# A graph transformer on one core: odd steps do values and output ahead of scores, weight loads are issued two steps ahead of their splits, and the softmax factor takes fewer operations

**Trace summary.** How to read it: one execution, slowest core, us unless ns; L and a number is a source line. 1 busy time by engine, 2 the same in 40 slices (tenths; PEclk the granted TensorE clock), 3 DMA queues, 4 the chain that set the end, 5 groups by cost and what they waited for, 6 DMA issues and landing times.

```text
span 1850.0 us, 30086 instructions
## 1 busy us (share of the span) xinstructions
PE 1627.1 (88%) x9608; PEld 915.0 (49%) x9609; DVE 1177.5 (64%) x2562; ACT 831.8 (45%) x1118; POOL 714.0 (39%) x614
## 2 busy tenths in 40 slices
PE   0899998995799998899999979999998999999887
PEld 0244443442345565554556545455555454556553
DVE  7787878874746557655575675556556564654664
ACT  2311111112555556445565554465555445555542
POOL 4002111112444456415354462544446344444642
PEclk7899999998799999999999999999998999999998
DMA  5000000000447788202796650177667104768721
GB/s 173 23 1 0 0 0 0 0 0 13 153 94 138 133 150 151 78 1 61 135 165 114 134 130 7 29 137 145 113 122 147 52 1 96 143 117 136 130 76 50
DMA packets 450852, 155.00 MB, mean 84 GB/s; under 512 B 423312, under 2 KB 434314, under 8 KB 450710
## 3 DMA queue, kind: packets, MB, share of 16 engines
q1 hardware_dynamic: 449746, 151.76, 40.8%
q10 hardware_dynamic: 964, 1.51, 0.3%
HBM read 43.18 MB, written 5.18 MB: 26 GB/s over the span
## 4 chain that ended last, share of the span: by engine, by line
PE 50%; issue 9%; DVE 6%; ACT 5%; DMA 2%; SPq 1%; POOL 1%; DVEq 0%; ACTq 0%; POOLq 0%
PE ps L1511 8%; PE ps L64 5%; PE psB L1491 5%; PE ps L66 5%; PE ps L65 5%; PE psA L64 3%; PE psA L65 3%; PE psA L66 3%; PE psB L64 2%; PE psB L66 2%; PE psB L65 2%; PE psA L1491 2%; ACT pr L1127 2%; PE ps L1525 1%; DVE oT L1311 1%
## 5 line engine op out<-in xcount | busy, mean ns | idle before, releaser
L1008 POOL TENSOR_TENSOR p<-pr,p 128x1280 f16<-128x1280 f32 x160 | 420.2, 2626 | 467.6 <-ACT p L1134 447.8
L393 DVE TENSOR_SCALAR oh_src<-iota,ids 128x1250 f16<-128x1250 f16 x352 | 191.4, 544 | 70.2 <-PE p_cnt L573 33.3
L573 PE MATMUL p_cnt<-oh_src,oh_dst 128*128 128x512 f16 (+1 forms) x1056 | 210.3, 343 | 27.4 <-DVE oh_dst L395 27.3
L1134 ACT ACTIVATE p<-pr 128x1280 f16<-128x1280 f32 x160 | 203.0, 1269 | 8.0 <-DMA pT<-p 0.2
L1511 PE MATMUL ps<-pT,v 128*128 128x256 f16 (+3 forms) x1600 | 190.2, 276 | 0.0
L1511 PEld LDWEIGHTS ps<-pT,v 128*128 128x128 f16 (+1 forms) x1600 | 159.7, 100 | 37.0 <-issue 4.4
L1289 DVE CUSTOM_DVE_ANT_0 psB<-psB,edges 128x1250 f32<-128x1250 f32 (+1 forms) x80 | 117.3, 1467 | 91.3 <-PE psB L1491 91.1
L1127 ACT ACTIVATE pr<-psA,small 128x1250 f32<-128x1250 f32 x80 | 104.1, 1302 | 152.1 <-DVE small L1289 152.1
L573 PEld LDWEIGHTS p_cnt<-oh_src,oh_dst 128*128 128x128 f16 x1056 | 86.9, 98 | 148.0 <-DVE oh_dst L395 87.8
L1127 ACT ACTIVATE pr<-psB,small 128x1250 f32<-128x1250 f32 (+1 forms) x80 | 103.9, 1299 | 99.4 <-DVE small L1289 99.4
L1289 DVE CUSTOM_DVE_ANT_0 psA<-psA,edges 128x1250 f32<-128x1250 f32 x80 | 116.9, 1461 | 45.0 <-PE psA L1491 44.6
(11 more groups left out here) (259 smaller groups left out, 3485.7 us busy)
## 6 DMA issues: line engine op xcount, KB each, us to landing
wstage<-in_m_w SPq DMA_DIRECT2D x16, 512.0 KB
pT<-p SPq DMA_TRANSPOSE x320, 3.5
wstage<-in_w_cond SPq DMA_DIRECT2D x8, 512.0 KB
pT<-in_wv SPq DMA_DIRECT2D x32, 128.0 KB, 2.4
pT<-in_wo SPq DMA_DIRECT2D x32, 128.0 KB, 2.6
wstage<-in_wq SPq DMA_DIRECT2D x6, 512.0 KB
wstage<-in_wk SPq DMA_DIRECT2D x6, 512.0 KB
x_scratch<-x SPq DMA_DIRECT2D x1, 2560.0 KB, 8.8
```

The lines of the kernel that those rows point to most:

```text
L393: dve.tensor_scalar(oh_src[:, slot, :], iota[:], ids[:, 0, bass.ds(i * SLOTS + slot, 1)], None, ALU.is_equal)
L573: last = pe.matmul(p_cnt[:, a:b], oh_dst[:, slot, :], oh_src[:, slot, a:b], start=False, stop=False)
L1008: pool.tensor_tensor(p16[:, n % 2, 1, :], pr[:, n % 2, :], p16[:, n % 2, 0, :], ALU.subtract).then_inc(p16_lo, 1)
L1134: act.activation(p16[:, n % 2, 0, :], pr[:, n % 2, :], ACT.Copy).then_inc(p16_hi, 1)
```

**Old kernel.**

| | before |
|---|---|
| median of 3 runs | 1850.66 us (1848.3 to 1853.25) |
| profiled execution | 1851.82 us, span 1850.0 us, mean granted clock 0.97 |
| PE busy | 1627.1 us (88%) |
| PE weight loads busy (overlap PE) | 915.0 us (49%) |
| DVE busy | 1177.5 us (64%) |
| ACT busy | 831.8 us (45%) |
| POOL busy | 714.0 us (39%) |
| DMA, mean share of 16 engines in 1220 to 1410 us | 0.78 |

**Computes.**

```python
for i in range(NUM_BLOCKS):                                   # 4
    y = _cond_layer_norm(x, cond, s1_w[i], s1_b[i], b1_w[i], b1_b[i])
    y = _sparse_attention(y, src, dst, wq[i], bq[i], wk[i], bk[i], wv[i], bv[i], wo[i], bo[i])
    x = x + y
    y = _cond_layer_norm(x, cond, s2_w[i], s2_b[i], b2_w[i], b2_b[i])
    y = jax.nn.relu(y @ m_w1[i] + m_b1[i]) @ m_w2[i] + m_b2[i]
    x = x + y
...
# _sparse_attention, 4 heads of 128
scores = jnp.einsum('ehd,ehd->eh', q[src], k[dst])
ex = jnp.exp(scores - smax[src])
attn = ex / denom[src]
out = jax.ops.segment_sum(attn[:, :, None] * v[dst], src, num_segments=N)
return out.reshape(N, D) @ wo + bo
```

**Patch.** On odd steps PE does the low values and the output ahead of the scores, and DVE the addition to x and the split of `oT` ahead of the mask; on even steps the order stays (scores, output, high values). The high split of a staged weight is two steps behind its issue and the low split three, and the loads are spaced four steps apart for the most part. The softmax factor is formed for a pair of tiles by one reciprocal, then one fused operation for each tile; the constant OS goes from 4 to 1/256 and w_o is scaled by 8 instead of 32. The second norm's tiles `xn` and `yn` go from `pr` to `qk`, `hid` from `qk` to `p16`, the first tick of the second norm comes one step earlier, and two up products stand ahead of the down products.

```diff
-OS = 4.0
+WO = 8.0
+OS = 1.0 / 256
...
-LOADS_STEP = {1: "m20", 4: "m21", 7: "m10", 10: "m11", 13: "cond2"}
-LOADS_NEXT = {16: "cond1", 19: "bv", 30: "q0", 33: "q1", 36: "k0", 39: "k1"}
+LOADS_STEP = {1: "m20", 5: "m21", 9: "m10", 13: "m11", 17: "cond2"}
+LOADS_NEXT = {21: "cond1", 25: "bv", 31: "q0", 35: "q1", 39: "k0", 41: "k1"}
+HIGH_AT = {k: 45 if k == 41 else k + 2 for k in {**LOADS_STEP, **LOADS_NEXT}}
+LOW_AT = {k: 45 if k == 41 else k + 3 for k in {**LOADS_STEP, **LOADS_NEXT}}
...
-TICKS_DRAIN = {41: (0, 1), 42: (2,), 43: (3,), 44: (4,), 45: (5,)}
+TICKS_DRAIN = {40: (0,), 41: (1,), 42: (2,), 43: (3,), 44: (4,), 45: (5,)}
+UPS_AHEAD = 2
...
-            seq.append(("up", (c + 1) * KD))
+            seq += [("up", (c + 1) * KD + j) for j in range(UPS_AHEAD)]
...
-        xn = [pr[:, i, 0:D] for i in range(2)]
-        yn = [pr[:, i, D:2 * D] for i in range(2)]
+        qk_f32 = qk[:].rearrange("p a b c -> p (a b c)").bitcast(F32)
+        xn_of = {False: [pr[:, i, 0:D] for i in range(2)],
+                 True: [qk_f32[:, i * 2 * D:i * 2 * D + D] for i in range(2)]}
...
     (ACT body)
+                    values(b, n)
+                    if n < STEPS and n in high:
+                        split(names[i], loads_before(b) + i)
+                        i += 1
                     if n < STEPS:
                         exponential(b, n)
-                    values(b, n)
                     if n < STEPS:
                         rows_high(b, n)
...
     (DVE softmax factor)
-                m = small[0:rows(n % NT), n % 8, :]
-                dve.wait_ge(exp_done, b * STEPS + n + 1)
-                dve.reciprocal(m[:, 2:3], m[:, 1:2])
-                dve.tensor_scalar(m[:, 3:4], m[:, 0:1], -NOEDGE / KAPPA / 8, OS / WS, ALU.is_lt, ALU.mult).then_inc(inv_done, 1)
+                pair = small[:, n % 8:n % 8 + 2, :]
+                dve.wait_ge(exp_done, b * STEPS + n + 2)
+                dve.reciprocal(pair[:, :, 2:3], pair[:, :, 1:2]).then_inc(inv_done, 1)
...
-                dve.tensor_scalar(m[:, 3:4], m[:, 3:4], m[:, 2:3], None, ALU.mult).then_inc(out_scaled, 1)
+                for i in range(2):
+                    m = small[0:rows((n + i) % NT), (n + i) % 8, :]
+                    dve.tensor_scalar(m[:, 3:4], m[:, 0:1], -NOEDGE / KAPPA / 8, m[:, 2:3], ALU.is_lt,
+                                      ALU.mult).then_inc(out_scaled, 1)
...
     (DVE body)
+                    if n % 2:
+                        output(b, n)
+                        values(b, n)
                     if n < STEPS:
                         mask(b, n)
-                    if 2 <= n < STEPS + 2:
-                        scale(b, n - 2)
-                    if 1 <= n <= STEPS:
-                        inverse(b, n - 1)
+                    if n % 2 and 3 <= n <= STEPS + 1:
+                        inverse(b, n - 3)
                     v_jobs(b, V_STEPS.get(n, ()))
-                    output(b, n)
-                    values(b, n)
+                    if n % 2 == 0:
+                        output(b, n)
...
     (PE body)
+                    if n % 2:
+                        values_low(b, n)
+                        output(b, n)
                     if boundary:
                         project(b, n // NT)
                         output(b, n)
...
-                    if not boundary:
+                    if n % 2 == 0 and not boundary:
                         output(b, n)
...
+                    second_half(b, drain_ticks(n), last)
+                    if n % 2 == 0 and not boundary:
                         values_high(b, n)
-                    values_low(b, n)
...
-                    second_half(b, drain_ticks(n), last)
```

More of the change, by code:

```diff
@@ L738, in mlp_sequence @@
         if c < 2:
-            seq += [("up", (c + 1) * KD + j) for j in range(1, KD)]
+            seq += [("up", (c + 1) * KD + j) for j in range(UPS_AHEAD, KD)]
     if not last:
@@ L811, in transformer @@
         rstd = sb("rstd_b", [P, NT, 4], F32)
-        xn = [pr[:, i, 0:D] for i in range(2)]
-        yn = [pr[:, i, D:2 * D] for i in range(2)]
+        qk_f32 = qk[:].rearrange("p a b c -> p (a b c)").bitcast(F32)
+        xn_of = {False: [pr[:, i, 0:D] for i in range(2)],
+                 True: [qk_f32[:, i * 2 * D:i * 2 * D + D] for i in range(2)]}
+        yn_of = {False: [pr[:, i, D:2 * D] for i in range(2)],
+                 True: [qk_f32[:, i * 2 * D + D:(i + 1) * 2 * D] for i in range(2)]}
         pTv = [pT[:, :, i, :].rearrange("p a (t c) -> p a t c", t=NT) for i in range(2)]
@@ L818, in transformer @@
         x_in = wide.rearrange("p (t d) -> p t d", t=NT)
-        hid = qk[:].rearrange("p a b c -> p (a b c)").bitcast(F32)[:, 0:2 * 512].rearrange("p (a c) -> p a c", a=2)
+        hid = p16[:].rearrange("p a b c -> p (a b c)").bitcast(F32)[:, 0:2 * 512].rearrange("p (a c) -> p a c", a=2)
         psA, psB, ps6, ps7 = ps("psA", 3 * 512), ps("psB", 3 * 512), ps("ps6", 512), ps("ps7", 512)
@@ L871, in scale_of, with late_scale @@
             return 1.0 if name[0:2] in ("co", "bv") else WS
+        def late_scale(j):
+            return WS if j < 2 else WO
         def late_halves(j):
@@ L958, in body @@
                 i = 0
-                for n in range(STEPS + 1):
-                    if n >= 1:
+                for n in range(DRAIN):
+                    if 1 <= n <= STEPS:
                         turn_high(b, n - 1)
@@ L1064, in split, with norm @@
                 act.activation(high, raw, ACT.Copy, scale=scale_of(name)).then_inc(stage_hi, 1)
-            def norm(i, before):
+            def norm(i, before, second=False):
                 t = i % NT
                 act.wait_ge(rstd_done, before + i + 1)
-                act.activation(xn[i % 2], x[:, t, :], ACT.Identity, bias=rstd[:, t, 2:3],
+                act.activation(xn_of[second][i % 2], x[:, t, :], ACT.Identity, bias=rstd[:, t, 2:3],
                                scale=rstd[:, t, 1:2]).then_inc(xn_done, 1)
@@ L1094, in late_high @@
                 act.wait_ge(late_in, (b + 1) * (len(LATE) * 64))
-                act.activation(high, raw, ACT.Copy, scale=WS).then_inc(late_hi, 1)
+                act.activation(high, raw, ACT.Copy, scale=late_scale(j)).then_inc(late_hi, 1)
             for kind, k in first_sequence():
@@ L1142, in values @@
                     act.wait_ge(values_done, b * H * GROUPS + G + 1)
-                    act.activation(oT[:, 0, 0:w], ps6[:, 0:w], ACT.Copy, scale=1.0 / (WS * OS)).then_inc(oT_hi, 1)
+                    act.activation(oT[:, 0, 0:w], ps6[:, 0:w], ACT.Copy, scale=OS).then_inc(oT_hi, 1)
             def body(b, last):
                 names = block_loads(last)
-                steps = LOADS_STEP if last else {**LOADS_STEP, **LOADS_NEXT}
+                high = [HIGH_AT[k] for k in (LOADS_STEP if last else HIGH_AT)]
                 i = 0
@@ L1160, in body @@
                     v_jobs(b, V_STEPS.get(n, ()))
-                    if n - 1 in steps:
+                    second_half(b, drain_ticks(n))
+                    if n >= STEPS and n in high:
                         split(names[i], loads_before(b) + i)
                         i += 1
-                    if n == min(TICKS_DRAIN):
-                        act.wait_ge(p16_lo, (b + 1) * STEPS)
-                    second_half(b, drain_ticks(n))
+                act.wait_ge(p16_lo, (b + 1) * STEPS)
                 second_half(b, mlp_sequence(last))
@@ L1171, in second_half @@
                     if kind == "norm":
-                        norm(k, norms_before(b))
+                        norm(k, norms_before(b), k < NT)
                     elif kind == "turn":
@@ L1209, in stats, with norm @@
                 dve.bn_aggr(mv[:, i % NT, :], bn[:, i % NT, :]).then_inc(stats_done, 1)
-            def norm(i, before):
+            def norm(i, before, second=False):
                 dve.wait_ge(xn_done, before + i + 1)
                 dve.wait_ge(scale_done, before + i + 1)
-                dve.scalar_tensor_tensor(yn[i % 2], norm_bank[i % 2], 1.0, xn[i % 2], ALU.add, ALU.mult).then_inc(yn_done, 1)
+                dve.scalar_tensor_tensor(yn_of[second][i % 2], norm_bank[i % 2], 1.0, xn_of[second][i % 2], ALU.add,
+                                         ALU.mult).then_inc(yn_done, 1)
             def turn(i, before):
@@ L1240, in late_low @@
                 dve.wait_ge(late_hi, b * len(LATE) + (j + 1))
-                dve.scalar_tensor_tensor(low, raw, WS, high, ALU.mult, ALU.subtract).then_inc(late_lo, 1)
+                dve.scalar_tensor_tensor(low, raw, late_scale(j), high, ALU.mult, ALU.subtract).then_inc(late_lo, 1)
             for kind, k in first_sequence():
@@ L1293, in inverse @@
             def inverse(b, n):
-                m = small[0:rows(n % NT), n % 8, :]
-                dve.wait_ge(exp_done, b * STEPS + n + 1)
-                dve.reciprocal(m[:, 2:3], m[:, 1:2])
```

(65 more changed lines are left out.)

**Effect.** The kernel now needs 3.0% less time.

| | before | after |
|---|---|---|
| median | 1850.52 us (1848.3 to 1853.25) | 1795.86 us (1793.74 to 1795.93) |
| ratio, 95% interval | | 0.9701 [0.9684, 0.9718] |
| span of the profiled execution | 1850.0 us | 1794.1 us |
| PE busy | 1627.1 us (88%) | 1606.6 us (90%) |
| DVE busy | 1177.5 us (64%) | 1158.1 us (65%) |

The kernel is 54.7 us faster; the forecast was 60.

The account below looks back on a forecast made before the run. The prediction took PE to bound the attention steps. Its terms, 43 (oT) + 11 (addition to x) + 15 (drains) - 9 (new waits) = 60 us, took 1850.7 to about 1791 us, range 1769 to 1820.

Parts of the forecast that it names:

- PE bounds the attention steps and loses only short waits; the change removes no PE work: Attention steps: PE is busy nearly throughout at full granted clock, losing short waits for DVE; its work stays.
- The longer way from the low values to their output covers the oT chain, 43 us of 47.9: Output products: about 4.2 us of PE work before the output covers the oT wait, gaining 43 of 47.9 us.
- The addition to x gives back 11 of 13.2 us: Output products: the wait for the addition to x, which frees ps7, gives 11 of 13.2 us.
- 9 us of new small waits for loads and transposes: Loads and transposes colliding at a faster pace, and tighter steps at head boundaries, cost 9 us.
- the likely route to a slower time: Low values, 1.77 us earlier, find transposes not landed: 1.0 us for each of 80 groups, about 1870 us.
- No new wait for the exponential: Scores: a tile pair keeps the same work between scores tiles in a bank, so no new exponential wait.
- 15 us from the drains, as shorter waits: Four drains: later splits, an earlier first tick and separate buffers take about 5 us each, 15 after what stays.
- Nothing from the feed-forward part: Feed-forward parts: the forecast's sum has no term for them.
- The fewer factor operations are off the path: Softmax factor: having fewer of its operations is off the path, with no gain counted in the sum.

**Why the prediction's total held and several of its terms did not.**

The main cause: in the attention steps PE no longer waits for the low half of oT, 36.6 us in 56 waits before and none after. The changed kernel is 54.7 us faster (1850.52 to 1795.86 us), and by the profiled executions the time went in three places: 28.9 us in the attention steps (other waits took back the rest), 15.2 in the drains and 11.0 in the feed-forward parts. The attention share takes two parts of the change together. The new order of products alone took 1853.85 us (the kernel before, on that chip, 1849.98), the new slots of the weight loads and splits alone 1858.15, both together 1821.93 (before 1848.87): 27 us less. With the order alone two thirds of the oT wait in the attention steps went, but PE's waits for the addition to x rose from 11.7 to 27.2 us, and 9.2 us of waits for projections and transposes were new.

In the changed kernel the order pays only with ACT's high weight split in its new place. ACT works its queue in order, and two traced weights landed 4.2 and 4.7 us after their issue, where an attention step takes 5.4. With the split at the end of an even step, right ahead of the oT split of the odd step, ACT first waits for the weight (2.00 us in one traced case), then splits (1.06 us), and oT, the output product and PE come behind. The changed kernel with that one split moved there took 1847.16 us, 51 us of the gain gone, with 51.5 us of waits for oT over the whole span instead of 11.7. Of the 43 us that its attention steps are longer, 11 are not idle time: PE is busy longer with the same products, as 20 of them took 4.01 us instead of 2.35 behind a wait of 2.03. Placed in the odd step behind the oT split, two steps from the issue, the same wait (1.18 us) is covered:

```profile
883.82 0.37 ACT L1153 ACTIVATE oT<-ps 128x256 f16<-128x256 f32 x1
...
885.37 1.06 ACT L1074 ACTIVATE w<-wstage 128x1024 f16<-128x1024 f32 x1 [1.18 <-DMA wstage<-in_m_w]
...
886.03 0.38 PE L64 MATMUL ps<-w_o,oT 128*128 128x512 f16 x1
```

DVE's low split placed one step earlier, with ACT's left alone, did not change the time (1796.18 us).

That the same place is what spoiled the order alone is not shown by a run. Its trace agrees in part: the attention steps of the first three blocks, with ten splits each, took 0.4 to 0.6 us more than before, those of the last, with five, 4.7 us less. But most of what it lost is waits for the addition to x, behind DVE's late mask and low split. The order with splits in the new place and loads still three steps apart was not run, so what the wider spacing adds is open.

Point by point.

- *PE bounds the attention steps and loses only short waits; the change removes no PE work.* Right: in the second block the attention steps have 1335 products before and after, with PE busy for 212.6 and 210.6 us, while their length fell from 224.2 to 216.6.
- *The longer way from the low values to their output covers the oT chain, 43 us of 47.9.* The mechanism is right, the size nearly: 47.9 us fell to 11.7, by 36.2. The 36.7 us inside the attention steps are gone entirely; what is left lies in the drains (11.3 us before, 11.7 after), which the forecast had counted in. What the forecast did not see is the condition: it credited the order with this and the load slots only with the drain, and with the order alone the attention steps gained 3.2 us, not 29.
- *The addition to x gives back 11 of 13.2 us.* This step failed. The wait grew to 19.4 us, by 3.2 in the attention steps and 3.0 in the drains. At a head's start the odd step's output follows 1.08 us of low values, where 1.77 us of scores stood between before, and DVE's mask and addition of the even step are not done: 1.24 us there instead of 0.97. The way is shorter for `ps7`, the bank that the addition frees, where the change makes it longer for oT.
- *9 us of new small waits for loads and transposes.* Under-sized: 15.3 us of PE waits for transposes, which did not exist before. They stand nearly all at the high values (13.5 us), not at the low values that were moved ahead (1.8), which the forecast took for the likely route to a slower time. With 43 us for oT, 11 for x and 9 against, the forecast had 45 us for the attention steps, and 28.9 were measured: the attention sum was too large by 16.
- *No new wait for the exponential.* Right: no row of scores waiting for ACT appears.
- *15 us from the drains, as shorter waits.* Right in size, 15.2 us, but by luck for more than half: PE's idle time in the four drains fell by only 5.9 us, and the other 9.4 are the same products done in less busy time (70.7 us before, 61.3 after), since the granted clock rose. The second block's drain before and after (length, then busy time and count of PE, weight loads, DVE, ACT and POOL, granted clock, DMA share, GB/s) shows it, 0.86 against 1.00:

```profile
1073.00:1097.88 24.88, 17.59 (x117) 11.79 (x116) 17.29 (x38) 10.91 (x17) 16.47 (x24) 0.86 0.51 111
...
1053.00:1074.33 21.33, 15.00 (x117) 10.75 (x117) 18.59 (x38) 10.84 (x16) 17.65 (x27) 1.00 0.73 159
```

Of the drains' waits, those for `yn` fell from 14.9 to 1.9 us, as forecast, while those for x (1.5 to 4.5) and transposes (0 to 3.7) took part of it back. One part of the gain is the weight that held ACT 4.81 us: the load slots alone took 7 us from the drains, and put 7.5 on the feed-forward parts. The kernel with both order and slots kept drains of 89.6 us, and the rest, to 83.1, came with the earlier tick and the separate buffers, which no run parted from each other.
- *Nothing from the feed-forward part.* This term was left out of the forecast: 11.0 us. One up product ahead instead of two makes the changed kernel 4.4 us slower (1800.27 us). The rest was not isolated; it comes with the other tick and buffer changes, as a kernel with the old order but those changes has the whole 11 us.
- *The granted clock was left out of the sum.* Before, PE stood idle 2.95 us and 3.49 us in a drain, and the stretches right after ran at half clock: a product of 512 columns took 0.61 us instead of 0.38. In the second block, from the last scores to the next block's first ones, the mean was 0.97 of full clock, after the change 1.00. Products added in the idle time kept the clock up and made the kernel before 2.3 us faster net (1847.7 us).
- *The fewer factor operations are off the path.* Nearly: with the old ones put back the changed kernel took 1797.76 us, 1.9 us more (some 4.6 by the ratios to the kernel before) and within the scatter, with 1.5 us instead of 1.2 at the head starts.

The total, 60 forecast and 54.7 measured, was near by luck as well as by the mechanism: an attention sum 16 us too large met 11 us of feed-forward gain that had not been counted, and more than half of the drains' 15 us came from a clock that had not been counted either.

A check of the sizes: a listed wait costs a little more than its figure, as it is counted from the modelled end of the last product. Products of 512 columns start 0.22 us apart and are shown 0.38 us long, so each wait adds 0.16 us. In the attention steps 71 waits of 50.5 us before and 30 of 28.7 after then make (50.5 + 11.4) - (28.7 + 4.8) = 28.4 us, against 28.9 measured. The Trainium skill, page "TensorE: Matmul & The Clock Gate", section "Wait — 56ns, not 53.3ns?", gives 215.7 ns from start to start at 512 columns and full clock; the trace agrees (0.22 us).

**What to carry to other kernels.**

When a queue is reordered to lengthen the way between a producer and its consumer, list everything else that stands in the helper engines' queues in that stretch: one operation that waits for a transfer, at the wrong place by one slot, cost 51 of 55 us here. Place work that waits for a transfer behind the operation that the bounding engine needs next. The place counted more than the time to landing: in the changed kernel ACT still stands 0.6 to 2.7 us for most weights in the attention steps, and PE waits for no oT there. Judge parts of such a change in pairs, as each of these two alone came out slower and together they gave half of the gain. And where idle time shrinks, look at the granted clock as well as at the waits: in the drains it was worth more than the idle time itself.

**What the runs showed of the hardware.**

A low split of a weight on DVE (both inputs in SBUF, 128x1024) takes 1.22 us by itself. Where it begins during POOL's subtraction (also from SBUF), it ends 1.07 to 1.10 us after POOL's end, whatever the overlap: in the kernel with the order alone, POOL ends at 939.23 and the split, begun at 937.42, at 940.31. That was so for 14 of the 28 splits of this shape in the kernel before (2.19 us mean against 1.22), 14 of 28 with the order alone (2.56 us) and 3 of 28 after the change. The Trainium skill, page "SBUF — State Buffer", section "Who interferes with whom", says that a DVE instruction with two SBUF inputs contends with a GpSimd instruction that reads SBUF, and that the second to issue is blocked until the first is done; these durations agree (1.08 us behind POOL's end, 1.22 alone). What these longer splits cost in time was not isolated.

In the kernel before, idle PE times of 2.95 and 3.49 us in a drain were each followed by products at half clock (0.61 us for 512 columns, 0.29 for 128 instead of 0.22), while waits of up to 1.6 us in the drain of the changed kernel were mostly followed by products of the usual 0.38 and 0.22 us. The length of the last wait does not decide it alone: in the changed kernel's third drain a wait of 1.38 us was followed by products of 0.60 and 0.31 us (drain's mean clock 0.92), while in the second drain one of 1.39 us was not.
